# Attention probabilities turned by DMA instead of by TensorE, with the loop over heads unrolled

## The edit

- The loop over pairs of heads is unrolled: all 64 blocks stand in the programs, and two more steps drain the pipeline.
- TensorE no longer transposes. ScalarE writes the high half of the exponentials from SBUF to SBUF (`Eh`, fp16), VectorE writes 6 of 8 remainders of a block (`El`, fp16), GpSimd the other 2; then SyncE issues transposing DMAs of 128 x 2048 fp16 (512 KB), one for `Eh` and one for `El` of each tile: 8 in a block.
- Values are split before they are turned, and turned by two transposing DMAs of 128 x 512 fp16 in a block.
- Exponentials lie in three half buffers, scores in three pairs of PSUM banks (the two banks for transposes go). The products with the values of block n run in blocks n + 1 and n + 2.

```diff
-    PV_CUT = [[0, 0, 2, 5], [5, 7, 9, 11], [11, 11, 13, 16]]
+    PAIRS = 3
+    POOL_LO = ((1, 1), (3, 1))
+    PV_CUT = (9, 13, 5, 9)
...
+            def turn_exps(u):                      # SyncE
+                n, t = u // TPB, u % TPB
+                at = lambda T: T[n % 2][:, :, t * P:(t + 1) * P]
+                if t == 0 and n >= 2:
+                    sp.wait_ge(pv_done, n - 1)
+                sp.wait_ge(exps_hi, 2 * u + 2)
+                sp.dma_start_transpose(at(Th), Eh[u % 2][:, :]).then_inc(hi_turned[u % 2], 16)
+                wait_low(sp, 2 * u)
+                wait_low(sp, 2 * u + 1)
+                sp.dma_start_transpose(at(Tl), El[u % 2][:, :]).then_inc(lo_turned[u % 2], 16)
...
+            def low(s):                            # GpSimd, 2 of 8 in a block
+                u, half = s // 2, s % 2
+                pool.wait_ge(exps_hi, s + 1)
+                pool.wait_ge(lo_turned[u % 2], 16 * (u // 2))
+                pool.tensor_tensor(El[u % 2][:, keys_of(half)], E[s % 3][:, :], Eh[u % 2][:, keys_of(half)],
+                                   ALU.subtract).then_inc(pool_lo, 1)
...
-            def turn(n, t, g):                     # TensorE
-                if g % (NG // 2) == 0:
-                    pe.wait_ge(exps_ready, n * (2 * TPB) + (2 * t + CREDIT - 1 + g // (NG // 2)))
-                pe.wait_ge(turned_lo, n * GS + (t * NG + g - 1 + CREDIT))
-                for i in range(GK):
-                    kt = g * GK + i
-                    mm = pe.transpose(turned[g % 2][:, i, :], E[(t + 1) % 2][:, kt * P:(kt + 1) * P], S.ident[:, :])
-                mm.then_inc(exps_turned, 1)
...
+            def values(m, k0, k1):                 # TensorE
+                h = m // NB
+                if k0 == 0:
+                    if m:
+                        pe.wait_ge(ya_added, m)
+                    pe.wait_ge(v_turned, 32 + 32 * NB * h)
+                    for i in range(2):
+                        pe.wait_ge(hi_turned[i], 32 * (m + 1))
+                        pe.wait_ge(lo_turned[i], 32 * (m + 1))
...
+            for n in range(N + 2):
+                if real: score(n * TPB)
+                if 2 <= n: values(n - 2, PV_CUT[3], PV_CUT[1])
+                if ahead: project(K, h + 1, b, k_made)
+                if 2 <= n: values(n - 2, PV_CUT[1], KT)
+                if real: score(n * TPB + 1)
+                if n + 1 < N: project(Q, (n + 1) // NB, (n + 1) % NB, q_made)
+                if 2 <= n: outputs(obank, n - 2, 0, ya_made)
+                if real: score(n * TPB + 2)
+                if 1 <= n <= N: values(n - 1, 0, PV_CUT[2])
+                if 2 <= n: outputs(mbank, n - 2, 2, yb_made)
+                if real: score(n * TPB + 3)
+                if 1 <= n <= N: values(n - 1, PV_CUT[2], PV_CUT[3])
+                if ahead: project(V, h + 1, b, v_made)
...
-            def evacuate(n, t, g, m):              # ScalarE, four to a tile
-                dst = turned_to(Th, m, t, g)
-                act.wait_ge(exps_turned, n * GS + (t * NG + g + 1))
-                act.activation(dst, turned[g % 2][:, :, :], ACT.Copy).then_inc(turned_hi, 1)
+            def exps_high(s):                      # ScalarE, two to a tile
+                u = s // 2
+                act.wait_ge(exps_ready, s + 1)
+                act.wait_ge(hi_turned[u % 2], 16 * (u // 2))
+                act.activation(Eh[u % 2][:, keys_of(s % 2)], E[s % 3][:, :], ACT.Copy).then_inc(exps_hi, 1)
...
-            def evacuate(n, t, g, m):              # VectorE, four to a tile
-                dve.wait_ge(turned_hi, n * GS + (t * NG + g + 1))
-                dve.tensor_tensor(turned_to(Tl, m, t, g), turned[g % 2][:, :, :], turned_to(Th, m, t, g),
-                                  ALU.subtract).then_inc(turned_lo, 1)
+            def exps_low(s):                       # VectorE, 6 of 8 in a block
+                u, half = s // 2, s % 2
+                if on_pool(s):
+                    return
+                dve.wait_ge(exps_hi, s + 1)
+                dve.wait_ge(lo_turned[u % 2], 16 * (u // 2))
+                dve.tensor_tensor(El[u % 2][:, keys_of(half)], E[s % 3][:, :], Eh[u % 2][:, keys_of(half)],
+                                  ALU.subtract).then_inc(exps_lo, 1)
```

More of the change, by code:

```diff
@@ L225, in attention_stage @@
     KT = TOK // P
-    GK = 4
-    NG = KT // GK
-    PV_CUT = [[0, 0, 2, 5], [5, 7, 9, 11], [11, 11, 13, 16]]
+    HALF = TOK // 2
+    N = NH * NB
+    NU = N * TPB
+    PAIRS = 3
+    POOL_LO = ((1, 1), (3, 1))
+    PV_CUT = (9, 13, 5, 9)
     with ExitStack() as ctx:
@@ L239, in attention_stage @@
         Ql = [sb(f"queries_lo{i}", [P, TB], FP16) for i in range(2)]
-        vft = sb("values_by_feature", [P, TB], FP32)
-        E = [sb(f"exponentials{i}", [P, TOK], FP32) for i in range(2)]
+        vfh, vfl = sb("values_by_feature_hi", [P, TB], FP16), sb("values_by_feature_lo", [P, TB], FP16)
+        E = [sb(f"exponentials{i}", [P, HALF], FP32) for i in range(3)]
+        Eh = [sb(f"exps_hi{i}", [P, TOK], FP16) for i in range(2)]
+        El = [sb(f"exps_lo{i}", [P, TOK], FP16) for i in range(2)]
         Th = [sb(f"turned_hi{i}", [P, KT, TB], FP16) for i in range(2)]
@@ L255, in attention_stage @@
         oscales = sb("out_scales", [P, DM], FP32)
-        bo_sb = sb("bo", [P, DM], FP32)
+        bo_sb = vfl[:, :].bitcast(FP32)
         halfmax = sb("halfmax", [P, TPB, 2], FP32)
         negmax = sb("negmax", [P, TPB], FP32)
-        rowsum = [sb(f"rowsum{i}", [P, TPB, 2], FP32) for i in range(2)]
+        rowsum = [sb(f"rowsum{i}", [P, TPB, 2], FP32) for i in range(3)]
         rsum = sb("rowsum_both", [P, TPB], FP32)
         rinv = sb("rowsum_inverse", [P, TPB], FP32)
-        scores = ctx.enter_context(nc.psum_tensor("a_scores", [P, TOK], FP32))
-        turned = [ctx.enter_context(nc.psum_tensor(f"a_turned{i}", [P, GK, P], FP32)) for i in range(2)]
+        scores = ctx.enter_context(nc.psum_tensor("a_scores", [P, PAIRS * HALF], FP32))
         obank = ctx.enter_context(nc.psum_tensor("a_out", [P, TB], FP32))
         mbank = ctx.enter_context(nc.psum_tensor("a_proj", [P, TB], FP32))
-        scores_half, exps_turned, pv_done = sem("scores_half"), sem("exps_turned"), sem("pv_done")
-        v_made, v_turned, q_made, k_made = sem("v_made"), sem("v_turned"), sem("q_made"), sem("k_made")
+        scores_half, pv_done = sem("scores_half"), sem("pv_done")
+        v_made, q_made, k_made = sem("v_made"), sem("q_made"), sem("k_made")
         ya_made, yb_made = sem("ya_made"), sem("yb_made")
-        exps_ready, turned_hi, v_stored = sem("exps_ready"), sem("turned_hi"), sem("v_stored")
+        exps_ready, exps_hi = sem("exps_ready"), sem("exps_hi")
         v_hi, q_hi, k_hi, o_hi = sem("v_hi"), sem("q_hi"), sem("k_hi"), sem("o_hi")
-        half_ready, negmax_ready, turned_lo = sem("half_ready"), sem("negmax_ready"), sem("turned_lo")
+        half_ready, negmax_ready, exps_lo = sem("half_ready"), sem("negmax_ready"), sem("exps_lo")
         v_lo, q_lo, k_lo, o_lo = sem("v_lo"), sem("q_lo"), sem("k_lo"), sem("o_lo")
@@ L279, in attention_stage @@
         rsum_ready = sem("rsum_ready")
+        pool_lo = sem("pool_lo")
+        hi_turned, lo_turned = [sem(f"hi_turned{i}") for i in range(2)], [sem(f"lo_turned{i}") for i in range(2)]
+        v_turned = sem("v_turned")
         w_raw, wo_raw, bo_raw = sem("w_raw"), sem("wo_raw"), sem("bo_raw")
@@ L288, in attention_stage, with on_pool, lows, wait_low @@
         Q, K, V = range(3)
[L289 to L302, removed]
+        def on_pool(s):
+            return ((s // 2) % TPB, s % 2) in POOL_LO
+        def lows(s):
+            mine = on_pool(s)
+            return sum(on_pool(i) == mine for i in range(s + 1))
+        def wait_low(engine, s):
+            engine.wait_ge(pool_lo if on_pool(s) else exps_lo, lows(s))
+        def keys_of(half):
+            return slice(half * HALF, (half + 1) * HALF)
+        def pair_of(s):
+            return scores[:, (s % PAIRS) * HALF:(s % PAIRS + 1) * HALF]
         @block.sync
@@ L311, in load_qkv, with turn_values @@
             def load_qkv(h):
[L312 to L313 removed]
+                sp.dma_start(codes[:, :], wqkv_codes[h]).then_inc(w_raw, 16)
+                sp.dma_start(scales[:, :], wqkv_scales[h]).then_inc(w_raw, 16)
             def load_o(h):
[L316 to L317 removed]
+                sp.dma_start(ocodes[:, :], wo_codes[h]).then_inc(wo_raw, 16)
+                sp.dma_start(oscales[:, :], wo_scales[h]).then_inc(wo_raw, 16)
+            def turn_exps(u):
[8 more added lines that the diff above has]
+                sp.dma_start_transpose(at(Tl), El[u % 2][:, :]).then_inc(lo_turned[u % 2], 16)
+            def turn_values(h, b):
+                tiles = slice(b * TPB, (b + 1) * TPB)
+                sp.wait_ge(v_hi, h * NB + b + 1)
+                sp.dma_start_transpose(Vh[h % 2][:, tiles, :], vfh[:, :]).then_inc(v_turned, 16)
+                sp.wait_ge(v_lo, h * NB + b + 1)
```

(282 more changed lines are left out.)

119 lines of the change are left out of this document (16 added, 103 removed).

## The program it belongs to

```python
# x: 2048 x 256 (normed), 16 heads of width 128; weights are codes * scales
q = x @ (wq_codes * scales) + bq          # k and v likewise
scores = einsum('bhqk', q, k) / sqrt(128) # 16 heads x 2048 x 2048
attn = softmax(scores, axis=-1)
out = einsum('bqhd', attn, v)             # 2048 x (16 * 128)
return out @ (wo_codes * scales) + bo     # added to the residual
```

## Where the time went without the edit

| What | Value |
|---|---|
| Median of 3 runs | 3592.12 us |
| Profiled execution, its span | 3590.0 us |
| TensorE busy, share of the span | 3338.1 us, 93% |
| VectorE | 2507.8 us, 70% |
| ScalarE | 1685.3 us, 47% |
| GpSimd | 732.3 us, 20% |
| Moved by DMA | 54.47 MB, mean 15 GB/s |
| Stretch 700 to 1300 us: TensorE busy | 593.63 of 600 us, granted clock 0.99 |
| the same stretch: VectorE, ScalarE, GpSimd | 432.61, 361.93, 36.42 us |
| One block of 512 queries, from 2205.27 to 2239.27 us on VectorE | 34.0 us |

### Profiler output for the unedited kernel

How to read it: one execution, slowest core, us unless ns; L and a number is a source line. 1 busy time by engine, 2 the same in 40 slices (tenths; PEclk the granted TensorE clock), 3 DMA queues, 4 the chain that set the end, 5 groups by cost and what they waited for, 6 DMA issues and landing times. The chain is left out here.

```text
span 3590.0 us, 52978 instructions
## 1 busy us (share of the span) xinstructions
PE 3338.1 (93%) x18986; PEld 2386.3 (66%) x18986; DVE 2507.8 (70%) x3687; ACT 1685.3 (47%) x2960; POOL 732.3 (20%) x661
## 2 busy tenths in 40 slices
PE   5999999999999999999999999689999765689999
PEld 4666666666666666666666666478888655578887
DVE  7776776777777677677777677665555699665555
ACT  3665665655656566566566566412222220222222
POOL 2000000000000000000000000025555246045554
PEclk9999999999999999999999999889999877799999
DMA  1000000000000000000000000000000101000001
GB/s 58 13 4 11 13 4 10 13 4 11 4 13 10 4 13 10 5 10 13 5 10 13 5 10 1 18 10 24 24 26 15 40 12 36 18 19 23 23 23 33
DMA packets 31873, 54.47 MB, mean 15 GB/s; under 512 B 8464, under 2 KB 20240, under 8 KB 31248
## 3 DMA queue, kind: packets, MB, share of 16 engines
q1 hardware_dynamic: 31632, 51.36, 4.6%
HBM read 47.16 MB, written 4.19 MB: 14 GB/s over the span
## 5 line engine op out<-in xcount | busy, mean ns | idle before, releaser
L612 DVE TENSOR_TENSOR a_turned_lo<-a_turned,a_turned_hi 128x512 f16<-128x512 f32 x1028 | 705.1, 686 | 534.4 <-ACT a_turned_hi L537 527.1
L537 ACT ACTIVATE a_turned_hi<-a_turned 128x512 f16<-128x512 f32 x1028 | 616.6, 600 | 525.9 <-PE a_turned L415 525.9
L530 ACT ACTIVATE a_exponentials<-a_scores,a_negmax 128x1024 f32<-128x1024 f32 x512 | 572.6, 1118 | 267.1 <-DVE a_negmax L653 267.1
L606 DVE TENSOR_REDUCE a_halfmax<-a_scores 128x1 f32<-128x1024 f32 x512 | 623.2, 1217 | 13.1 <-PE a_scores L390 12.8
L415 PEld LDWEIGHTS a_turned<-identity_sb,a_exponentials 128*128 128x128 f32 x4112 | 509.2, 141 | 171.0 <-issue 5.6
L415 PE MATMUL a_turned<-identity_sb,a_exponentials 128*128 128x128 f32 x4112 | 609.4, 273 | 2.3 <-DVE a_turned_lo L612 2.3
L390 PE MATMUL a_scores<-a_keys_hi,a_queries_hi 128*128 128x512 f16 x1024 | 392.8, 384 | 24.7 <-issue 23.0
L401 PE MATMUL a_out<-a_turned_hi,a_values_hi 128*128 128x512 f16 x1040 | 394.2, 379 | 0.0
L401 PE MATMUL a_out<-a_turned_lo,a_values_hi 128*128 128x512 f16 x1040 | 394.2, 379 | 0.0
L401 PE MATMUL a_out<-a_turned_hi,a_values_lo 128*128 128x512 f16 x1040 | 394.2, 379 | 0.0
L390 PE MATMUL a_scores<-a_keys_lo,a_queries_hi 128*128 128x512 f16 x1024 | 392.2, 383 | 0.0
(11 more groups left out here) (285 smaller groups left out, 5656.3 us busy)
## 6 DMA issues: line engine op xcount, KB each, us to landing
me_raw<-in_experts_w SPq DMA_DIRECT2D x48, 384.0 KB, 3.0
a_codes<-in_wqkv_codes SPq DMA_DIRECT2D x18, 385.5 KB, 3.1
a_scales<-in_wqkv_scales SPq DMA_DIRECT2D x18, 384.0 KB, 3.6
a_out_codes<-in_wo_codes SPq DMA_DIRECT2D x17, 128.0 KB, 2.1
a_out_scales<-in_wo_scales SPq DMA_DIRECT2D x17, 128.0 KB, 2.1
residual<-in_x SPq DMA_DIRECT2D x4, 512.0 KB, 5.6
heads_by_token<-l_features SPq DMA_DIRECT2D x4, 512.0 KB, 3.1
l_tables<-heads_by_token SPq DMA_DIRECT2D x4, 512.0 KB, 4.7
```

The costliest lines, as they stand in the source:

```text
L530: act.activation(E[t % 2][:, keys], scores[:, keys], ACT.Exp, bias=negmax[:, t:t + 1], scale=SCALE, accum_out=rowsum[qq][:, t, half:half + ...
L537: act.activation(dst, turned[g % 2][:, :, :], ACT.Copy).then_inc(turned_hi, 1)
L606: dve.tensor_reduce(halfmax[:, t, half:half + 1], scores[:, half * 2 * TB:(half + 1) * 2 * TB], AX.X, ALU.max).then_inc(half_ready, 1)
L612: dve.tensor_tensor(turned_to(Tl, m, t, g), turned[g % 2][:, :, :], turned_to(Th, m, t, g), ALU.subtract).then_inc(turned_lo, 1)
```

## Forecast, written ahead of the run

TensorE was taken to bound the attention, at 34.0 us a block. From 3592 us, 480 us of transposes came off, and 10 us of pipeline drain and 64 x 1 us of waits were added: 3186 us, predicted as 3185, range 3095 to 3590 us.

## Timing with the edit

The edit saved 0.79% of the run time.

The kernel took 3564.78 us (median of 4 runs, 3560.14 to 3564.94) against 3592.44 us before: a ratio of 0.9921, 95% interval 0.9907 to 0.9935. That is 27.7 us less, where about 407 us less were forecast.

A forecast was written before the change was run, and what follows sets the result against it.

The forecast's parts named there:

- the upper part of the range: Whole kernel, up to 3590 us: the case in which the queue of transposing DMAs is the limit.
- TensorE's relief: TensorE per block: 17 groups of transposes at 0.44 us go, 7.5 us less, leaving about 26.5 us; 480 us over 64 blocks.
- The room on the other engines: Per block, work on VectorE (24 us) and ScalarE (some 23 us) fits under TensorE's 26.5 us, VectorE narrowly.
- The waits between engines: Some new waits between engines in each block, 1 to 1.5 us; the sum uses 64 x 1 us.
- The low end of the range: Whole kernel, 3095 us: the case with no new waits.
- the forecast's risk: 512 KB transposing DMAs take over 4 us without overlap; at 5 us, block 42.5 us, kernel 4136 us; chance of slower 0.23.

## Afterwards

### Why the prediction was right about the work and wrong about the time

The forecast was 3185 us, with 0.75 for faster and 0.02 for the same; the kernel took 3564.78 us against 3592.44, nearly the same. That this lies inside the stated range of 3095 to 3590 us is luck: the upper part of the range stood for a DMA queue as the limit, and that was not the cause.

**TensorE's relief: nearly right.** The forecast took 7.5 us of transposes off a block of 512 queries and left TensorE about 26.5 us, 480 us less over the 64 blocks. In a block of the kernel after TensorE is busy 27.5 of 34.4 us, and over the whole kernel 419 us less than before.

**The room on the other engines: right.** VectorE was put at 24 us a block and ScalarE at 23; the trace has 23.6 and 19.0 us of 34.4. Within VectorE's sum the six remainders, put at 8.2 us at most, took 9.3 us.

**The waits between engines: the step that failed.** The forecast allowed "1 to 1.5 us a block" for them. They are 6.9 us of TensorE's block in the trace. With 6.9 us a block in place of the 1 us that its sum uses, the sum gives 3564 us; that this comes so close is chance, as the relief was smaller and the start earlier than in the sum. The forecast compared sums of busy time and did not lay VectorE's program beside the scores: a remainder of the tile before stands between the two row maxima of a tile, the exponentials wait for the second maximum, and the next scores for a PSUM pair that the exponentials free; projections wait for banks that VectorE empties behind those maxima. Four times in a block the second maximum started 3.5 to 5.2 us after the first. **The main cause of the small gain is this order on VectorE.** With the remainders moved behind the second maximum, and the same work otherwise, the kernel took 3160.72 us instead of 3564.78, a block 28.04 us instead of 34.42, and TensorE's waits in a block fell to 1.3 us, what the forecast had allowed. So the time taken off TensorE was turned into waits on a ring of TensorE, VectorE and ScalarE, and was there to be had. (The low end of the range, 3095 us, was given as the time without new waits; the forecast's own terms make 3122 us of that.)

**Part of the waits came from GpSimd, whose two remainders of a block the forecast gave no price.** Two remainders of VectorE that ran beside GpSimd's took 2.01 and 2.47 us instead of 1.22, between two maxima. With GpSimd's remainders put back to VectorE alone the kernel took 3460.95 us, 104 us less. With that and the order changed it took 3208.65 us, so the order is worth 252 us by itself, without that crowding.

**The transposing DMAs: the forecast's risk, not the cause.** It feared a DMA of 512 KB that takes over 4 us and does not overlap. They landed after 4.2 to 4.3 us, but overlapped: in one block of the kernel after three were issued at 1388.40, 1390.67 and 1393.95 us, 2.27 and 3.28 us apart. With the remainders behind the second maximum they landed after 4.4 and 4.7 us, some 36 us for the eight of a block one after the other, and a block took 28.04 us. With three quarters of the exponentials' turning left out the kernel took 3558.16 us, 7 us less than with all of it.

**What the 27.7 us are was not isolated.** In the profiled executions, 31.6 us apart, the first row maximum starts 17.2 us earlier than before (47.4 instead of 64.6 us), the stretch from there to the start of the last one is 22.0 us shorter (2182.5 instead of 2204.5 us), and what follows is 7.6 us longer. In that stretch a middle block takes 34.4 us against 34.0 before. On the other side TensorE waited 23.0 us for issue ahead of score matmuls before, and the unrolled program has no passes of a loop; and in the last head, with no keys and values to project any more, blocks of the kernel after follow each other in 28.7 to 29.0 us. None of this was tried alone.

### What to carry to other kernels

When a stage is taken off the busiest engine, adding up busy time tells what could be gained; whether it is gained depends on what stands in front of the operation that others wait for, in its engine's program. Look for deferrable work between the two halves of a result that everyone needs, and put it behind. Moving work to a helper engine is to be judged in the final order: the same two remainders on GpSimd cost 104 us in one order and saved 48 us in the other.

### What the runs showed of the hardware

Where VectorE and GpSimd each subtracted two SBUF tensors at the same time, the one that began later waited for the other. GpSimd's lines of the kernel after, beside VectorE's that began at 1377.11 and 1391.46 us:

```profile
1375.91 2.13 POOL L400 TENSOR_TENSOR a_exps_lo<-a_exponentials,a_exps_hi 128x1024 f16<-128x1024 f32 x1 [14.34 <-ACT a_exps_hi L570]
1390.72 2.12 POOL L400 TENSOR_TENSOR a_exps_lo<-a_exponentials,a_exps_hi 128x1024 f16<-128x1024 f32 x1 [12.69 <-ACT a_exps_hi L570]
1392.80 2.83 POOL L382 TENSOR_TENSOR a_wqkv_hi<-a_codes,a_scales 128x768 fp32r<-128x768 f32 x1
1395.55 1.87 POOL L383 TENSOR_TENSOR a_codes<-a_codes,a_scales 128x768 f32<-128x768 f32 x1
```

GpSimd's remainders ended at 1378.04 and 1392.84 us, VectorE's at 1379.12 and 1393.93 us: 1.08 and 1.09 us later, nearly a whole remainder (1.22 us), however long they had been open. GpSimd's next operation then took 2.83 us, 1.0 us longer than the like one after it and than the same one in the kernel before (1.82 us on average from 700 to 1300 us). The Trainium skill's page "SBUF — State Buffer", section "Who interferes with whom", says that a VectorE instruction with two SBUF inputs contends with a GpSimd instruction that reads SBUF, that the ports which the two share are an exclusive lock, and that the order of issue decides who blocks. The trace agrees: VectorE's remainder, opened second, took 2.01 and 2.47 us instead of 1.22, and GpSimd's next operation, opened behind it, 2.83 us instead of 1.82.

The transposing DMAs kept up in the run with the order changed, at 170 GB/s, but with a DMA share of 0.91: there they have little room left. Whether they are the next limit was not tried.
